# Mixer layer: where the next block's first weight split is issued, and where the step sizes are clamped

### What does this kernel compute?

```python
def _L0_attn_ref(u, W_in, conv_w, conv_b, dt_bias, A_log, D, norm_w, W_out):
    zxbcdt = jnp.einsum('bld,ed->ble', u, W_in)
    z = zxbcdt[..., :D_SSM]
    xBC = zxbcdt[..., D_SSM:D_SSM + CONV_DIM]
    dt = zxbcdt[..., D_SSM + CONV_DIM:]
    xc = lax.conv_general_dilated(xBC.transpose(0, 2, 1), conv_w, window_strides=(1,), padding=[(D_CONV - 1, 0)], feature_group_count=CONV_DIM, dimension_numbers=('NCH', 'OIH', 'NCH'))
    xBC = _silu((xc + conv_b[None, :, None]).transpose(0, 2, 1))
    ...
    dt_s = jax.nn.softplus(dt + dt_bias)
    dA = jnp.exp(dt_s * A)
    ...
        state = dA_t[:, :, None, None] * state + x_t[..., None] * dB[:, :, None, :]
        y = jnp.einsum('bn,bhpn->bhp', C_t, state)
    ...
    yg = y * _silu(z)
    yn = yg * lax.rsqrt(jnp.mean(yg * yg, axis=-1, keepdims=True) + EPS) * norm_w
    return jnp.einsum('bld,ed->ble', yn, W_out)
```

### What does the change do?

The split of the next block's first unit leaves the seam: its high half is issued on ACT at the end of the third tile (q = 2), its low half on POOL in the fourth tile (q = 3), behind the third tile's `rms`. There are three such splits, into the second, third and fourth block. The clamp of `d_x` at zero, a 128 x 64 DVE operation, moves from the chain of `log1p` to the end of `softplus`, behind the operation that releases ACT's exponential, where nothing waits for its completion at once.

```diff
@@ POOL, mixer @@
                             if u == NWU - 1:
                                 next_rows(0)
                                 next_rows(1)
-                            if i * BPB * NWU + w + 1 < NB * NWU:
+                            if u < NWU - 1:
                                 unit_lo(w + 1)
                             if u == 0 and (i or j):
                                 rms(j * TB - 1)
...
                                 rms(n - 1)
                             if 1 <= q < TB - 1:
                                 next_rows(q + 1)
+                            if q == TB - 1 and (i, j) != (BATCH - 1, BPB - 1):
+                                unit_lo((j + 1) * NWU)
                             if n:
                                 after(m_yc, n, TPB - 1)
                                 after(m_xD, n + 1, TPB)
@@ ACT, mixer @@
                             w = j * NWU + p
-                            if u != 5 and i * BPB * NWU + w + 1 < NB * NWU:
+                            if u not in (5, NWU - 1):
                                 unit_hi(w + 1)
...
                             else:
                                 rows_hi()
+                            if q == TB - 2 and (i, j) != (BATCH - 1, BPB - 1):
+                                unit_hi((j + 1) * NWU)
@@ DVE, softplus @@
                             own.step(dve.tensor_scalar(d_q[:], d_x[:], -1.0, None, ALU.mult))
                             dve.tensor_tensor(d_z[:], d_x[:], d_q[:], ALU.min).then_inc(m_dx, 1)
+                            own.mark(dve.tensor_scalar(d_x[:], d_x[:], 0.0, None, ALU.max))
@@ DVE, log1p @@
                             own.step(dve.scalar_tensor_tensor(d_p[:], d_p[:], 1.0, d_z[:], ALU.add, ALU.mult))
-                            own.step(dve.tensor_scalar(d_x[:], d_x[:], 0.0, None, ALU.max))
                             own.step(dve.scalar_tensor_tensor(dts[:], d_p[:], 2.0, d_x[:], ALU.mult, ALU.add))
```

### Where does the old version spend its time?

How to read it: one execution, slowest core, us unless ns; L and a number is a source line. 1 busy time by engine, 2 the same in 40 slices (tenths; PEclk the granted TensorE clock), 3 DMA queues, 4 the chain that set the end, 5 groups by cost and what they waited for, 6 DMA issues and landing times. The chain is left out here.

```text
span 1536.3 us, 22698 instructions
## 1 busy us (share of the span) xinstructions
PE 1485.0 (97%) x8434; PEld 1273.2 (83%) x8434; DVE 1037.0 (68%) x1750; ACT 784.5 (51%) x1343; POOL 782.5 (51%) x480
## 2 busy tenths in 40 slices
PE   6999999999999998999999999899999999999999
PEld 5878999998877687788788779678779999999877
DVE  7583665666456798689778869865845566666455
ACT  3312666666522467566566656644125566666311
POOL 3103777777355335545543743652026767776342
PEclk9899999999999999999999999998999999999999
DMA  8032677876544120021012011023225788876253
GB/s 306 28 113 85 239 275 253 278 279 241 184 168 132 46 84 15 15 69 42 1 56 69 1 42 42 19 69 136 74 68 189 244 279 284 278 258 235 73 173 123
DMA packets 70717, 213.78 MB, mean 139 GB/s; under 512 B 8080, under 2 KB 8080, under 8 KB 69712
## 3 DMA queue, kind: packets, MB, share of 16 engines
q1 hardware_dynamic: 48528, 154.66, 28.6%
q0 software_dynamic: 11360, 37.23, 8.1%
q10 hardware_dynamic: 10720, 20.45, 3.7%
HBM read 179.28 MB, written 33.03 MB: 138 GB/s over the span
## 5 line engine op out<-in xcount | busy, mean ns | idle before, releaser
L609 POOL TENSOR_TENSOR g_lo<-g_raw,g_hi 128x1408 fp32r<-128x1408 f32 x54 | 179.0, 3314 | 122.9 <-ACT g_hi L770 120.6
L609 POOL TENSOR_TENSOR u_lo<-u_raw,u_hi 128x1408 fp32r<-128x1408 f32 x54 | 174.3, 3227 | 63.3 <-ACT u_hi L770 63.3
L1797 PE MATMUL bank<-u_hi,xgT 128*128 128x352 f32 x624 | 168.5, 333 | 0.0
L1797 PE MATMUL bank<-g_hi,xgT 128*128 128x352 f32 x624 | 163.4, 324 | 0.0
L1820 PE MATMUL bank<-d_hi,hT 128*128 128x512 f32 (+1 forms) x468 | 159.5, 395 | 3.7 <-DVE hT L1109 3.7
L639 POOL DMA_INDIRECT xg<-token_x,row_of x78 | 86.8, 1113 | 143.2 <-DVE row_of L1254 126.5
L819 ACT ACTIVATE gate<-bank 128x512 f32<-128x512 f32 (+1 forms) x48 | 28.6, 596 | 220.6 <-PE bank L1750 220.6
L693 POOL TENSOR_TENSOR w_hl<-w_raw,w_hl 128x1024 fp32r<-128x1024 f32 x35 | 86.1, 2461 | 97.5 <-ACT w_hl L770 97.5
L1765 PE MATMUL bank<-d_hi,hT 128*128 128x512 f32 (+1 forms) x384 | 128.4, 407 | 4.3 <-DVE hT L1109 3.7
L1271 DVE TENSOR_TENSOR d_lo<-d_raw,d_hi 128x1024 fp32r<-128x1024 f32 x54 | 106.1, 1965 | 28.7 <-ACT d_hi L770 28.7
L1750 PE MATMUL bank<-xs,g_hi 128*128 128x512 f32 (+1 forms) x384 | 120.6, 397 | 3.2 <-issue 1.5
(11 more groups left out here) (262 smaller groups left out, 3695.0 us busy)
## 6 DMA issues: line engine op xcount, KB each, us to landing
g_raw<-in_w_gate SPq DMA_DIRECT2D x54, 704.0 KB, 5.8
u_raw<-in_w_up SPq DMA_DIRECT2D x54, 704.0 KB, 6.6
d_raw<-in_w_down SPq DMA_DIRECT2D x54, 512.0 KB, 4.9
w_raw<-in_w_in SPq DMA_DIRECT2D x36, 512.0 KB, 3.5
routed_y<-ys ACTq DMA_DIRECT2D x32, 512.0 KB, 4.5
d_raw<-in_w_down SPq DMA_DIRECT2D x54, 192.0 KB, 5.3
token_x<-xn SPq DMA_DIRECT2D x8, 1024.0 KB, 6.1
X<-in_x SPq DMA_DIRECT2D x4, 1024.0 KB, 10.2
```

What stands on the lines that cost most here:

```text
L609: pool.tensor_tensor(half_of(piece, 1, s), raw_at[piece][s % RING][:], half_of(piece, 0, s).bitcast(F), ALU.subtract)\
L1797: ins = pe.matmul(dst[:, 0:FE], xgT[:, n % 2, hx, kc], half_of(piece, hw, NS + j)[:, kc], start=(m == 0), stop=(m == 3 * KD - 1))
```

### How fast was the old version?

| what | value |
|---|---|
| median of three runs (lowest, highest) | 1531.86 us (1530.51, 1539.28) |
| the profiled execution's own time | 1538.07 us |
| its span | 1536.3 us |
| PE busy | 1485.0 us (97%) |
| DVE busy | 1037.0 us (68%) |
| ACT busy | 784.5 us (51%) |
| POOL busy | 782.5 us (51%) |
| granted PE clock, mean | 0.983 |
| mixer, first unit's to last unit's weight product | about 522 to 958 us of the span |

### What did the forecast say?

PE was taken as nearly always busy, waiting mainly at three seams. Seams -3.0, fourth-tile losses +1.8, clamp -0.3 and clock -0.4 sum to -1.9 us, that is 1530.0 us, range 1526.5 to 1534.5.

### What happened to the run time?

Run time stayed within half a per cent, down by 0.29%.

| what | before | after |
|---|---|---|
| median of 20 runs each | 1534.43 us (1530.51 to 1545.76) | 1529.80 us (1524.44 to 1537.66) |
| ratio, 95% interval | | 0.9971 (0.9957 to 0.9985) |
| profiled execution, its span | 1538.07, 1536.3 us | 1527.5, 1525.8 us |
| granted PE clock, mean | 0.983 | 0.988 |
| PE busy | 1485.0 us | 1478.2 us |

The kernel became 0.29% faster, which is 4.4 us of 1534.43 (2.3 to 6.6 us by the interval). The median of before stood at 1531.86 us after three runs and at 1534.43 us after twenty, so the change is read from the ratio and not from the difference to the first median.

The account below looks back on a forecast made before the run.

Parts of the forecast that it names:

- The seam: Three block seams: without ACT's split, its chain, xw and the decays come about 1.0 us earlier each, 3 us less.
- The fourth tile of the second block: POOL's moved split stalls DVE's fourth product with L, delaying PE's product, which has no slack: about 1.0 us lost.
- The fourth tiles of the first and third block: POOL's split moved there too, but PE's state product leaves more slack: 0.4 us lost in each.
- The clamp: Only moved on an engine working without pause: saves at most 0.2 us a block, 0.3 us in all.
- The clock: Shorter idleness at the seams may spare some of the reduced clock after them: 0.4 us less.
- The way to the other side: DVE stalls cost 1.2 us in all three fourth tiles, and PE's idleness lowers its clock, about 1 us each: 1535.5 us.

Follow-up runs that it names:

- second set: The changed kernel run once more, unaltered, for a second trace and beside the other kernels in time; ratio 0.9961 (0.9940 to 0.9982) against the kernel before.

### Why was the prediction right in its time and too small in its change?

The forecast was 1530.0 us (1526.5 to 1534.5) and the measurement 1529.8 us, but the agreement owes something to the baseline: against the median of three runs the forecast was 1.9 us less, and the measured change is 4.4 us less (2.3 to 6.6), against a median of before that had risen by 2.6 us with more runs. The direction held; the change was sized at less than half.

**Main cause.** Two shortenings of the chains that PE waits for. First, ACT no longer splits a weight unit in the seam, which brings PE's first state products 0.92 to 0.95 us sooner in three blocks, 2.8 us in all, of which 1.6 us are given back in the tiles (1.13, 0.26 and 0.18), where the split now stands; 1.2 us are left. Second, taking one 128x64 clamp out of DVE's chain lets a convolution step start ahead of a GpSimd split instead of standing still behind it, in the second and fourth block, 0.94 us each; with 0.12 and 0.17 us in the other two this is 2.2 us. Together that is 3.4 us of shorter schedule, against 4.4 us measured (2.3 to 6.6); the difference is within the interval, and a higher granted clock, taken up below, is worth that much or more.

The traces before and after agree with the 3.4 us only when the clock is taken out. The mixer from its first product with the step sizes' weights to its last product with `L` took 481.53 and 479.81 us, 1.7 us less. But the stretches at 1.2 GHz were longer in the trace of the changed kernel: from the first to the second tile it took 21.70 against 20.11 us in the second block and 20.35 against 19.37 in the fourth, 2.6 us against the change. In the third block the lower clock cost the kernel before some 0.8 us (38.51 us from the running sums to the second tile, against 37.70 with the clamp alone moved and no fall there), which the changed one did not lose. That makes 1.7 + 2.6 - 0.8 = 3.5 us.

**The seam (forecast -3 us): right.** The forecast said that ACT's 1.1 us sets the seam and that GpSimd's own 2.4 us adds nothing. With the high half put back in the seam and the low half still moved out, GpSimd idled for 3.34 us, PE waited 2.42 us as before, and the distance from the running sums to the product with `xw` was 18.05 us, where the kernel before had 18.02 and the changed one 17.10. These are distances of the first block; the third is alike. In the second block the forecast had the wait in the wrong place (PE waited 0.64 us for `xw` and 2.07 us for DVE in front of the first product with `L`), but the same 0.95 us came out there with only the splits moved, as ACT's chain stands ahead of both.

**The fourth tile of the second block (forecast +1.0 us): right.** DVE's product with `L` took 1.82 us instead of 0.69, PE waited 0.98 us, and the stretch from the second to the fourth tile was 1.1 us longer (32.48 against 31.35 us). With the low half issued some microseconds sooner, in GpSimd's idle time, the stretch was 31.37 us and the wait was gone.

**The fourth tiles of the first and third block (forecast +0.4 us each): too large.** From the second tile's product with `L` to the next block they took 54.10 and 54.07 us against 53.84 and 53.89, so 0.26 and 0.18 us. In the first block DVE's product took 1.81 us there too, but the DVE operation behind it that frees PE's banks had waited 0.72 us for PE in the kernel before, and PE had no wait at its product with `L` in either.

**The clamp (forecast -0.3 us): this is the step that failed.** It measured 2.2 us. The forecast reasoned that the operation only moves on an engine that is busy throughout, so that no more than its 0.2 us can come of it. That counts lengths and leaves out the order against the other engine: DVE's next convolution step and GpSimd's split of a weight unit start at nearly the same time in the second and fourth block, and one of them stands still for the other. With the clamp alone moved, the kernel was at 0.9964 of before (0.9948 to 0.9980), and the way to the first product with `L` fell from 54.23 to 53.29 us and from 53.28 to 52.35. With the clamp done twice in the old place, it rose by 0.08 and 0.07 us only. A cost that is 0.94 us for the one operation and 0.08 for the next is the edge of a standstill, not a length. In the kernel before, the third of three convolution steps started within 0.01 us of the split and took 2.95 us; without the clamp ahead of it, it started 0.06 us sooner than the split and took 0.75 us, and DVE's next two operations, which read PSUM, ran under the split at their usual length. The rows needed for it were in the trace of before: three convolution steps at 4.52 us where the same three take 2.33 elsewhere, and PE's wait of 2.03 us for DVE in the fourth block, which the forecast's three seams leave out. The prediction used such a standstill for the fourth tile and didn't ask where else it was already being paid.

The Trainium skill, "SBUF — State Buffer", section "Who interferes with whom", says that a DVE instruction with two SBUF inputs, or in a 2-port mode, and a GpSimd instruction that reads SBUF take the shared ports for a whole instruction, and that the one issued first blocks the other fully. The traces agree on both sides: DVE's step stood still beside the split in the kernel before, where both are on record as starting within 0.01 us, and the split took 2.95 us instead of 2.40 behind DVE's step, which led by 0.06 us, in the changed one.

**The clock (forecast -0.4 us): right in kind, too small.** In the first and third block PE waited 2.4 to 2.6 us in the four kernels with the high half in the seam, and in four of these eight places the clock fell and the product with `xw` took 2.74 to 3.47 us. In the four traces with the high half moved out of the seam the wait was 1.5 to 1.6 us, and the product took 1.95 to 1.96 us in all eight places. Where the clock fell in the first block, the second tile came 0.8 us later (38.43 against 37.65 us behind the running sums, with the clamp alone moved against before); half of two places at 0.8 us makes an estimate of 0.8 us for these two seams. Eight places a side are few. Windows that show it, in the kernel before and in the changed one, at the third block's seam (the granted clock is the third number from the end):

```profile
836.00:840.00 4.00, 3.03 (x7) 1.55 (x8) 2.89 (x4) 3.92 (x12) 0.72 (x1) 0.75 0.30 119
```

```profile
831.00:835.00 4.00, 3.10 (x17) 2.18 (x17) 2.89 (x4) 3.92 (x12) 0.64 (x1) 1.00 0.00 0
```

The executions without a trace show more of it than these two seams. Each has its mean granted clock on record, and among the 136 executions that have it, each compared with the mean of its own kernel, 0.001 of that clock goes with 1.13 us of the span. The changed kernel ran at 0.9851 on the average of 20 executions and the kernel before at 0.9834 of 28: by that slope 1.9 us, an estimate, of the 4.1 us between their mean spans. What moved the clock is not shown by it; the wait's length alone is not the rule, as behind 1.9 to 2.1 us at the first product with `L` it fell in 15 of 16 places, and behind 2.4 to 2.6 us for `xw` in four of eight.

**The way to the other side (forecast 1535.5 us): it did not come.** It took full stalls in all three fourth tiles and a lower clock behind each. Only one fourth tile stalled PE by about 1 us, and the clock behind it stayed at 1.00.

**What stays open.** Each half of the change alone measured 5.5 us (clamp, 3.1 to 8.0) and 3.4 us (splits, 0.8 to 5.8), both together 4.4 and in a second set 6.0 us (2.8 to 9.2). So the halves add up to more than the whole, and that surplus goes with the granted clock. By the slope above, mean spans less the clock's share fell by 1.4 us with the clamp alone moved, 0.5 us with the splits alone, and 2.2 and 3.1 us with both, each with a standard error of some 0.6 us; the distances say 2.2, 1.2 and 3.4. The order is the same and the sizes are somewhat below. Why the clock was higher in one kernel's executions than in another's is open, and so is how much of it lies in the layers before and behind the mixer, where the traces before and after, with the same code there, differed by 4.0 and 4.8 us.

### What carries over to other kernels?

When two engines can make each other stand still, list every place in the trace where an operation takes several times its usual length, before costing a small move on either: 0.2 us taken from the chain ahead of such a place can yield the whole standstill or nothing. Put a wide GpSimd operation beside operations of DVE that read PSUM, not beside those that go from SBUF to SBUF: here it turned 1.1 us of loss into none. And take a small change from distances between the same two instructions in each trace, since these repeated to 0.1 us where whole spans of the same kernel differed by several.

### What did the runs show of the hardware that was not expected?

- Which engine stands still depends on who started first, and it works against GpSimd as well: its split took 2.40 us with DVE behind it and 2.95 us behind DVE's step.
- DVE operations on PSUM ran at their usual length beside the split (0.41 and 0.42 us), while a cast of only 32x256 elements from SBUF to SBUF beside it took 1.58 us instead of 0.28.
- Two operations on record as starting within 0.01 us of each other cost 2.2 us of standstill on DVE (2.95 us instead of 0.75), and a lead of 0.06 us was enough to turn the order.
- After a wait of about 2 us of PE at the first product with `L`, the clock was granted at 0.50 in 15 of 16 places, for about 7 or about 10 us, and the next tile came 20.1 us later with the one (second trace of the changed kernel) and 21.7 us with the other (first trace). Behind a wait of 2.4 to 2.6 us at the product with `xw` it fell in four of eight places, behind 1.5 to 1.6 us in none of eight.
